# Second attention of a four-layer block: scores on partitions 0-63, row matmuls on 64-127, each head's q and k loaded into both halves

**Profiler page.** The page is one execution under the profiler, slowest core; times in us unless marked ns, Lnnn a source line. Parts: engine busy times, 40 slices in busy tenths (PEclk is TensorE's granted clock), DMA queues, the critical chain, the costliest instruction groups (busy, mean ns, idle before and its releaser), DMA issues. The chain is left out here.

```text
span 1330.5 us, 22445 instructions
## 1 busy us (share of the span) xinstructions
PE 1273.1 (96%) x8134; PEld 729.4 (55%) x8134; DVE 955.4 (72%) x1664; ACT 861.5 (65%) x2406; POOL 189.8 (14%) x369
## 2 busy tenths in 40 slices
PE   5999999999988879999999999999999999999899
PEld 3677777777856643444444444444444444434577
DVE  4566666666667879888988889888888888846300
ACT  2566666666746420677777778777877778786442
POOL 3233333333453130000000000010000000000200
PEclk8999999999998975799999999999999999999899
DMA  2100000000000030000000000000000000000100
GB/s 79 71 10 1 9 10 10 9 1 4 1 1 0 1 148 27 17 20 21 21 22 22 7 16 21 22 16 7 21 21 22 4 19 4 6 5 1 36 17 16
DMA packets 21931, 25.58 MB, mean 19 GB/s; under 512 B 6277, under 2 KB 16293, under 8 KB 20582
## 3 DMA queue, kind: packets, MB, share of 16 engines
q1 hardware_dynamic: 21822, 24.15, 5.9%
HBM read 16.47 MB, written 5.24 MB: 16 GB/s over the span
## 5 line engine op out<-in xcount | busy, mean ns | idle before, releaser
L1206 DVE TENSOR_REDUCE rowmax<-psum 128x1 f32<-128x1024 f32 x512 | 602.8, 1219 | 86.6 <-PE psum L1076 86.4
L1311 ACT ACTIVATE pb<-psum 128x512 f32<-128x512 f32 x1024 | 531.9, 603 | 123.4 <-PE psum L1113 120.5
L1113 PE MATMUL psum<-qf,kf 64*128 64x512 f32 x1024 | 374.1, 441 | 1.6 <-ACT pb L1311 0.9
L1076 PE MATMUL psum<-kf,qf 64*128 64x512 f32 x1024 | 363.3, 454 | 6.3 <-DVE rowmax L1206 3.9
L1113 PEld LDWEIGHTS psum<-qf,kf 64*128 64x128 f32 x1024 | 171.1, 185 | 273.5 <-ACT pb L1311 253.1
L1101 PE MATMUL psum<-pb,vx 128*32 128x512 f32 x2048 | 273.6, 606 | 0.0
L1076 PEld LDWEIGHTS psum<-kf,qf 64*128 64x128 f32 x1024 | 166.4, 195 | 57.4 <-DVE rowmax L1206 31.5
L532 ACT ACTIVATE pr<-psum,nmax 128x128 f32<-128x128 f32 x256 | 93.9, 367 | 113.9 <-DVE nmax L475 113.8
L570 POOL TENSOR_TENSOR pr<-pr,rtotal 128x256 f32<-128x256 f32 (+1 forms) x256 | 110.5, 453 | 239.1 <-DVE rtotal L483 239.1
L474 DVE TENSOR_REDUCE nmax<-psum 128x2 f32<-128x256 f32 x128 | 53.7, 419 | 65.0 <-PE psum L343 65.0
L1345 POOL CAST nparts<-nfull 128x16 fp32r<-128x16 f32 x16 | 3.2, 197 | 665.2 <-DVE nfull L1215 665.2
(11 more groups left out here) (216 smaller groups left out, 1384.9 us busy)
## 6 DMA issues: line engine op xcount, KB each, us to landing
qf<-q_parts SPq DMA_DIRECT2D x30, 128.0 KB
kf<-k_parts SPq DMA_DIRECT2D x30, 128.0 KB
k_parts<-parts SPq DMA_DIRECT2D x4, 512.0 KB, 3.0
q_parts<-parts SPq DMA_DIRECT2D x4, 512.0 KB, 4.2
cos<-cos_table SPq DMA_DIRECT2D x1, 1024.0 KB
sin<-sin_table SPq DMA_DIRECT2D x1, 1024.0 KB
sumsT<-acc SPq DMA_DIRECT2D x60, 16.0 KB
attT<-acc SPq DMA_DIRECT2D x60, 16.0 KB
```

The lines of the kernel that those rows point to most:

```text
L1076: mm = nc.tensor.matmul(m.psum[:, M_B + (u % 2) * 2 + n % 2, :], qf[g0:g0 + HALFP, b, t * P:(t + 1) * P], kf[g0:g0 + HALFP, b, c * BANK:(c ...
L1113: nc.tensor.matmul(m.psum[:, bank, :], kf[g0:g0 + HALFP, b, t * P:(t + 1) * P], qf[g0:g0 + HALFP, b, c * BANK:(c + 1) * BANK], start=True, ...
L1206: nc.vector.tensor_reduce(rowmax[:, g % 2, u // 2, u % 2:u % 2 + 1], m.psum[:, M_B + (u % 2) * 2:M_B + (u % 2) * 2 + 2, :].rearrange("p b ...
L1311: nc.scalar.activation(pb[:, s % 3, c, :], m.psum[:, bank_of[(s, c)], :], ACT.Exp, scale=SCALE).then_inc(exp_ready, 1)
```

**Starting point.**

| what | value |
|---|---|
| median of 3 runs | 1331.21 us (1330.64 to 1332.17) |
| the profiled execution, its own time | 1332.31 us |
| its span | 1330.5 us |
| TensorE matmul busy | 1273.1 us, 96% |
| VectorE busy | 955.4 us, 72% |
| ScalarE busy | 861.5 us, 65% |
| L1206, VectorE, row maxima | 512 times, 1219 ns each, 602.8 us |
| L1311, ScalarE, exponentials | 1024 times, 603 ns each, 531.9 us |
| L1113, scores | 1024 times, 441 ns each, 374.1 us |
| L1076, row matmuls | 1024 times, 454 ns each, 363.3 us |
| L1101, weighing | 2048 times, 606 ns each, 273.6 us |
| granted TensorE clock, 580 to 1180 us of the span | 1.00 |
| DMA, whole span | mean 19 GB/s |

**Reference program.**

```python
q = rope((x @ Wq.T + bq).reshape(B, N, 16, 8).transpose(0, 2, 1, 3))     # all 2048 tokens attend to each other
k = rope((x @ Wk.T + bk).reshape(B, N, 16, 8).transpose(0, 2, 1, 3))
v = (x @ Wv.T + bv).reshape(B, N, 16, 8).transpose(0, 2, 1, 3)
attn = softmax(einsum('bhnd,bhmd->bhnm', q, k) / sqrt(8), axis=-1)
out = einsum('bhnm,bhmd->bhnd', attn, v)
return out.transpose(0, 2, 1, 3).reshape(B, N, 128) @ Wo.T + bo
```

**Patch.** The scores of every head use partitions 0-63 and its row matmuls 64-127, each with two slots. Each head's q and k are therefore loaded twice, once for either use, with a semaphore for each half and slot. The first head's early load goes to 64-127, and another load of it goes to 0-63. The copy that cleared the maxima's rows before a slot was used again (L1026) is gone, as the half of the row matmuls never holds maxima. The next load of rows waits for the maxima of the slot's last head, the next load of scores for its last weighing. The matmuls that fill TensorE in the lead (`keep_clock`) all run on partitions 0-63 into the bank of the weighing.

```diff
--- before.py
+++ after.py
@@ -816,7 +816,7 @@
     cols = slice(c * BANK, (c + 1) * BANK)
     sp.wait_ge(m.stored[u % 2], 16 * (u // 2 + 1))
     for j in range(PARTS):
-        part = slice(j * PARTS * HD1, (j + 1) * PARTS * HD1)
+        part = slice(HALFP + j * PARTS * HD1, HALFP + (j + 1) * PARTS * HD1)
         if i:
             sp.dma_start(m.kf[part, 0, cols].bitcast(F32), m.k_parts[:, 0:HD1, cols]).then_inc(m.first_k, 16)
         else:
@@ -946,7 +946,8 @@
         acc = sb("acc", [P, BANK])
         rlast = sb("rlast", [P, NT])
 
-        loaded = [sem(f"qk_loaded{b}") for b in range(2 * SLOTS)]
+        rows_loaded = [sem(f"rows_loaded{b}") for b in range(SLOTS)]
+        scores_loaded = [sem(f"scores_loaded{b}") for b in range(SLOTS)]
         vx_zeroed, vx_ready = sem("vx_zeroed"), sem("vx_ready")
         rows_ready, rows_reduced = sem("rows_ready"), sem("rows_reduced")
         nmax_ready, nhigh_ready, nparts_ready = sem("nmax_ready"), sem("nhigh_ready"), sem("nparts_ready")
@@ -985,16 +986,10 @@
 
             return halves[:, FIRST_HALF[t // TPB] + t % TPB, :]
 
-        def group(h):
-
-            return h % 2 * HALFP
+        SCORES, ROWS = slice(0, HALFP), slice(HALFP, P)
 
         def slot(h):
-            return h // 2 % SLOTS
-
-        def load_count(h):
-
-            return (LOAD if h % 4 else 0) + (h // 4) * (LOAD + 16)
+            return h % SLOTS
 
         bank_of, freed_by = {}, {}
         last_reader = {bank: None for bank in TURNING}
@@ -1014,24 +1009,33 @@
 
         @block.sync
         def _(sp):
-            def load(h):
-                g0, b = group(h), slot(h)
+            def load(h, half, loaded):
+                b = slot(h)
                 hd = slice(h * HD1, (h + 1) * HD1)
                 for j in range(PARTS):
-                    part = slice(g0 + j * PARTS * HD1, g0 + (j + 1) * PARTS * HD1)
+                    part = slice(half.start + j * PARTS * HD1, half.start + (j + 1) * PARTS * HD1)
                     q = m.q_parts[j, hd, :].rearrange("(o d) n -> o d n", o=1).broadcast_to([PARTS, HD1, N])
-                    sp.dma_start(qf[part, b, :].bitcast(F32), q).then_inc(loaded[h % 4], 16)
-                    sp.dma_start(kf[part, b, :].bitcast(F32), m.k_parts[:, hd, :]).then_inc(loaded[h % 4], 16)
-                if h >= 4:
-                    sp.dma_start(qf[g0 + QROWS:g0 + KROWS, b, :].bitcast(F32),
-                                 qf[g0 + KROWS:g0 + KROWS + PARTS, b, :].bitcast(F32)).then_inc(loaded[h % 4], 16)
+                    sp.dma_start(qf[part, b, :].bitcast(F32), q).then_inc(loaded[b], 16)
+                    sp.dma_start(kf[part, b, :].bitcast(F32), m.k_parts[:, hd, :]).then_inc(loaded[b], 16)
+
+            def load_rows(h):
+
+                if h >= SLOTS:
+                    sp.wait_ge(rows_reduced, (h - SLOTS + 1) * HALVES)
+                load(h, ROWS, rows_loaded)
+
+            def load_scores(h):
+
+                if h >= SLOTS:
+                    sp.wait_ge(av_done, (h - SLOTS + 1) * NT)
+                load(h, SCORES, scores_loaded)
 
             def max_rows(h):
 
-                g0, b = group(h), slot(h)
+                b = slot(h)
                 sp.wait_ge(nT_saved, h + 1)
                 for j in range(PARTS):
-                    sp.dma_start(qf[g0 + QROWS + j:g0 + QROWS + j + 1, b, :].bitcast(F32),
+                    sp.dma_start(qf[QROWS + j:QROWS + j + 1, b, :].bitcast(F32),
                                  nT[j * NT:(j + 1) * NT, :].bitcast(F32)).then_inc(max_rows_loaded, 16)
 
             def move_sums(h):
@@ -1043,15 +1047,17 @@
 
             sp.wait_ge(m.stored[0], 16 * NC)
             load_first(m, sp, 2 * NC - 1)
-            for h in range(1, 3):
-                load(h)
+            load_rows(1)
+            load_scores(0)
             max_rows(0)
-            load(3)
+            load_rows(2)
+            load_scores(1)
             for h in range(H1 - 1):
                 max_rows(h + 1)
-                if h + 4 < H1:
-                    sp.wait_ge(av_done, (h + 1) * NT)
-                    load(h + 4)
+                if h + 3 < H1:
+                    load_rows(h + 3)
+                if h + 2 < H1:
+                    load_scores(h + 2)
                 move_sums(h)
                 if h == 0:
                     for dst, src in loads:
@@ -1064,17 +1070,17 @@
             def rows(g, n):
 
                 t, c, u = n // NC, n % NC, n // 2
-                g0, b = group(g), slot(g)
+                b = slot(g)
                 if n == 0 and g == 0:
                     pe.wait_ge(m.first_k, 16 * PARTS * NC)
                 if g == 0 and n % UNITS_OF_CHUNK == 0:
                     pe.wait_ge(m.first_q[n // UNITS_OF_CHUNK], 16 * PARTS)
                 if n == 0 and g:
-                    pe.wait_ge(loaded[g % 4], load_count(g))
+                    pe.wait_ge(rows_loaded[b], (g // SLOTS + b) * LOAD)
                 if n % 2 == 0 and g * HALVES + u >= 2:
                     pe.wait_ge(rows_reduced, g * HALVES + u - 1)
-                mm = nc.tensor.matmul(m.psum[:, M_B + (u % 2) * 2 + n % 2, :], qf[g0:g0 + HALFP, b, t * P:(t + 1) * P],
-                                      kf[g0:g0 + HALFP, b, c * BANK:(c + 1) * BANK], start=True, stop=True)
+                mm = nc.tensor.matmul(m.psum[:, M_B + (u % 2) * 2 + n % 2, :], qf[ROWS, b, t * P:(t + 1) * P],
+                                      kf[ROWS, b, c * BANK:(c + 1) * BANK], start=True, stop=True)
                 if n % 2:
                     mm.then_inc(rows_ready, 1)
 
@@ -1105,13 +1111,14 @@
             def step(s):
 
                 h, t = s // NT, s % NT
-                g0, b = group(h), slot(h)
+                b = slot(h)
                 if t == 0:
+                    pe.wait_ge(scores_loaded[b], (h // SLOTS + 1) * LOAD)
                     pe.wait_ge(max_rows_loaded, (h + 1) * 32)
                 def scores(c):
                     bank = free_bank((s, c))
-                    nc.tensor.matmul(m.psum[:, bank, :], kf[g0:g0 + HALFP, b, t * P:(t + 1) * P],
-                                     qf[g0:g0 + HALFP, b, c * BANK:(c + 1) * BANK], start=True, stop=True).then_inc(st_ready, 1)
+                    nc.tensor.matmul(m.psum[:, bank, :], kf[SCORES, b, t * P:(t + 1) * P],
+                                     qf[SCORES, b, c * BANK:(c + 1) * BANK], start=True, stop=True).then_inc(st_ready, 1)
 
                 for c in range(NC):
                     n = UNITS + LEAD + s * NC + c
@@ -1169,20 +1176,18 @@
                         mm = nc.tensor.transpose(m.psum[:, bank, i * P:(i + 1) * P], m.xn[:, t * D:(t + 1) * D], m.ident[:, :])
                     mm.then_inc(turned, 1)
 
-            def keep_clock(g0):
-
-                rows_of = slice(g0, g0 + HALFP)
-                nc.tensor.matmul(m.psum[:, A_B if g0 else TURNING[1], :], m.fill[rows_of, 0:P], m.fill[rows_of, :],
-                                 start=True, stop=True)
+            def keep_clock():
+
+                nc.tensor.matmul(m.psum[:, A_B, :], m.fill[SCORES, 0:P], m.fill[SCORES, :], start=True, stop=True)
 
             for n in range(UNITS):
                 rows(0, n)
-                keep_clock(HALFP)
+                keep_clock()
             for n in range(LEAD):
                 if n == 8:
                     turn_max(0)
                 rows(1, n)
-                keep_clock(0)
+                keep_clock()
             for s in range(STEPS):
                 step(s)
             weigh(H1 - 1, NT - 2)
```

**Effect.** The kernel now needs 0.86% less time.

The changed kernel takes 1320.51 us (median of 4 runs, 1316.17 to 1322.94) against 1331.56 us (4 runs, 1330.64 to 1332.17). The ratio is 0.9914, with a 95% interval of 0.9887 to 0.9941: 11 us less.

What follows compares the result with a forecast made beforehand. The prediction took TensorE's order of work, not a load, to bound the head loop. From 1331.2 us it took 12.3 us for unshared halves and added 0.7 us for the maxima's rows: 1319.6 us, range 1315 to 1325.

Steps and rivals of the forecast that it cites:

- TensorE's order of work bounds the loop: Head loop: TensorE's order of work, not a load or VectorE, is the limit; weighing matmuls come every 2.60 us in steady steps.
- the steady step stays at 2.60 us: Head loop, steps with scores and row matmuls on different halves: the change is neutral there, the period keeping its 2.60 us.
- A shared half costs 0.44 us in each of two steps and nothing in the third: Last three steps of a head: sharing costs 0.44 us in two; shorter waits absorb it in the third.
- the turning of the maxima, sized at 0.21 us: Change of head: part of the 3.25 us period, sized as 3.25 - 3.04 = 0.21 us.
- 14 x 0.88 = 12.3 us: Changes of head: 0.88 us removed at each of 14 where row matmuls pass to a later head beside scores.
- 0.05 us a head, 0.7 us in all, for the maxima's rows: Before a head's first scores: new cost, as shorter steps leave hardly more than the 2.56 us the rows need to land.
- The way to slower: Changes of head: doubled loads share queues, delaying the maxima's rows 1.1 us at each of 14, about 1334 us; slower 0.03.

**Why the prediction was right.**

The main cause of the 11 us is that scores and row matmuls no longer share 64 partitions in the last three steps of a head. Two runs show it from both sides. With the sharing alone put back into the changed kernel it took 1330.1 us, 0.9995 of the kernel before (0.9985 to 1.0005). With the sharing alone taken out of the kernel before, its loads left single, it took 1320.5 us, 0.9915 (0.9895 to 0.9936), against 0.9914 for the full change.

- **TensorE's order of work bounds the loop, and the steady step stays at 2.60 us.** The second half holds: in the trace of the changed kernel the weighing matmuls of steady steps start 2.60 us apart, as before. The first is only a part of it. Each step has four scores and three banks for them, so the fourth score waits for ScalarE to free one: its weights are loaded at 695.92 us, after 0.28 us idle that an exponential of ScalarE ended, 0.62 us after the start of the third score (695.30 us) in place of 0.23 us. A steady step is a round through TensorE and ScalarE, with room for some more matmuls in it. TensorE's busy share doesn't show the difference: in the stretch from 560 to 1150 us it is busy 588.9 us before and 588.6 us after, but 3538 matmuls are recorded before and 3610 after. Matmuls that run side by side are counted once in busy time, matmuls in a row one after the other.
- **A shared half costs 0.44 us in each of two steps and nothing in the third.** The amounts hold. The two periods were 3.04 and 3.25 us and are 2.60 and 2.82 us, which is 0.44 and 0.43 us less; the turning of the maxima, sized at 0.21 us, is the 0.22 us between 2.60 and 2.82. The third was 2.59 and is 2.60 us. But no whole shared step is free. The weighing stands in the middle of a step, so three shared steps are two whole periods and half a period at either end, and it is the halves that cost nothing. In the period ahead of the 3.04 us, from 658.67 to 661.27 us and 2.60 us long, the second half already shares (a score at 660.24 us, a row matmul at 660.47 us). In the period of 2.59 us six of the eight matmuls are on one half, and from its first score to its last it is 1.18 us (668.55 to 669.73 us), as in a steady step. With two more shared steps, by a lead of 20 units in place of 12, the kernel before shows four long periods, 3.04, 3.03, 3.03 and 3.25 us, and the changed kernel stays at 2.60 and 2.82 us.
- **The mechanism.** On different halves a score and a row matmul start together (both at 694.74 us); on the same half each starts some 0.23 us after the one before (662.60, 662.84, 663.07 us). The Trainium skill, "TensorE: Matmul & The Clock Gate", section "The mechanism", says that matmuls on different row groups of the array overlap, starting some 4 ns apart. The trace agrees: pairs on different halves start within 10 ns. Four pairs in a row are four more gaps, 4 x 0.23 = 0.92 us; the period grew by 0.44 us. From the first score to the fourth it is 1.73 us (662.27 to 664.00) in place of 1.18 us (694.74 to 695.92), as 0.39 us of the 0.92 fell into the wait for ScalarE, and the weighing follows 0.31 us behind in place of 0.42 us. 0.55 - 0.11 = 0.44 us.
- **14 x 0.88 = 12.3 us.** The term was slightly small. A head takes 42.9 us before and 41.95 us after, 0.95 us less, so 14 changes of head give 13.3 us. The rest of 0.07 us a head is VectorE's: after the shared steps it worked through four maxima without a pause (669.78 to 674.40 us), a row matmul waited 0.52 us for it at 672.19 us, and two later periods took 2.70 and 2.69 us (670.15, 672.85 and 675.54 us) where one does after the change (2.70 us, 665.79 to 668.49 us).
- **0.05 us a head, 0.7 us in all, for the maxima's rows.** The sum is near, the picture isn't. In the profiled run the first scores of two heads came late and made the head longer, by 0.55 and 0.43 us (42.49 and 42.37 us against 41.94), 1.0 us in all, and the others by nothing; the first head is left out, as it starts while the granted clock changes in both kernels (42.80 and 42.46 us). In a normal head the two transfers of the maxima's rows are issued 0.6 us apart and the second lands 1.9 us later, 2.5 us in all, and the next head's first scores could start some 2.7 us after the first issue (701.39 and 704.10 us in one of the late heads, worked out below), so by this estimate 0.2 us are to spare. What costs time is a landing that takes 3 us. That 0.7 us stood in the sum and 1.0 us was measured is luck. 13.3 - 1.0 = 12.3 us, against 12.2 us measured between the first and the last turn of the maxima, and 11.0 us between the medians.
- **The way to slower, that doubled loads delay the maxima's rows by 1.1 us a head, didn't come.** Late rows there are, in two heads, but the doubled loads are not needed for them: with single loads and the halves apart, three heads were late by 0.3 to 0.7 us. The second set of loads raised the DMA share of the head loop from 0.06 to 0.09.

The sum came out close to the 1319.6 us that were forecast partly by luck, because two deviations have opposite signs: the gain a head was 0.07 us larger, 1.0 us in all, and the late rows cost 0.3 us more. The difference between the medians is about 1 us smaller than what the profiled head loop gained. How much of that is spread between runs (1316.2 to 1322.9 us) and how much later rows in other runs stays open.

**What to carry to other kernels.**

When matmuls of 64 rows are meant to run in pairs on the two halves of the array, follow the pairs through the order in which they are issued: a lead of a few steps, or a ring of buffers, can put two partners on one half for part of the time. A half for each use, not for each head's parity, keeps every pair apart, and a second copy of the operands was cheap here, where the DMA share of the head loop rose from 0.06 to 0.09. Read it from the starts of the matmuls and from the period of a step, not from the busy share, which stays near 100% either way. And look for a wait on another engine inside the step: work that falls into it costs nothing until the wait is full, here 0.4 us of the 0.92.

**What the runs showed of the hardware.**

- A small transfer, whose time to landing is 1.9 us in the median, takes up to 3.1 us now and then, at heads in the first half of the loop, with single and with doubled loads alike. One of the late ones, after the change: the rows are issued from 701.39 us, and the next head's first scores start at 705.03 us; 0.23 us steps from the pair at 703.87 us on would have brought the next one at 704.10 us. The profile names no releaser for this wait. The second of the two transfers is issued at 701.98 us and took 3.0 us to land, which is just ahead of 705.03 us, so it is read as a wait for the rows; with single loads the same wait is put down to the transfer by the profile itself.

```profile
701.39 1.18 SPq L1038 DMA_DIRECT2D qf<-nT  x2
...
705.03 0.47 PE L1120 MATMUL psum<-qf,kf 64*128 64x512 f32 x1 [0.77 <-issue]
```

  The longest landings were 2.8 us before, 3.0 us after, 2.9 us with the sharing put back and 3.1 us with single loads and halves apart; with the lead of 20 units they were 2.0 us and 1.9 us. In the kernel before a landing of 2.8 us made no head late; its steps ahead of the next head's first scores are longer. What makes a landing late wasn't tried.
- The granted clock in the lead, with TensorE issuing matmuls of the same shapes and busy 9.1 to 9.2 of the 10 us from 495 to 505 us in each kernel, was 0.50 throughout in the kernel before and with single loads and halves apart, and rose to 1.00 at about 506 us in the changed kernel, and in the same way (0.79 between 505 and 515 us, 1.00 from 515 to 535 us) with the sharing put back. Where it had risen, the lead took 42.7 us in place of 46.0 us. As the head loop began it fell to 0.50 once more in the changed kernel (0.66 between 536 and 546 us, 1.00 between 546 and 560 us). Nothing in these runs tells what decides it; it makes 3 us of spread that have nothing to do with the change.
